# Seven half-row buffers, quartered key loads, a projection in three buffers and a new slot table, in a kernel of two attention branches

## The chip, the core and the metric

One core of one Trainium2 chip. Five engines run their own instruction streams in order and meet only at semaphores: TensorE (PE; its weight loads are listed as PEld), VectorE (DVE), ScalarE (ACT), GpSimd (POOL) and SyncE (SP), which here issues all transfers. The metric is the device time of one execution in microseconds (us).

## The reference, cut to what matters

The input is x, 4096 rows of 256. It is layer-normalised, and two branches work on the result; the output is x plus both.

```
q, k, v = yat(x, w) = (x@w)^2 / (|x|^2 + |w|^2 - 2 x@w + eps), plus bias, times scale     # branch 1
for each of 16 heads of width 16:
    s = q @ k.T                                    # 4096 x 4096
    w = softmax(s*s / (|q|^2 + |k|^2 - 2*s*s + eps))
    out = w @ v;     then out @ wo + bo
for each of 2 layers (2048-row sequences of windows of 128 rows, 8 heads of width 64):  # branch 2
    qkv = shift(x) @ wqkv;  l2norm, rotary;  attention over this window and the last;  x += o @ wo
    h = layernorm(shift(x));  a, g = split(h @ w1 + b1);  x += (a * gelu(g)) @ w2 + b2
```

## The kernel before

There are three phases; every engine waits at the end of a phase for all of it.

**Phase 1, the projection** (functions `*_project`). It normalises x and turns it. Then come the values: 32 tiles of 128 rows, each a matmul on PE, a square on ACT, the denominator on DVE (L292, an addition of the row's norm in L295, a reciprocal in L298), and quotient, scale and bias on POOL. Then come queries and keys, in 32 blocks of 128 features by 512 rows (`BLOCKS`; two buffers). A block is a matmul (L455), square and distance base on ACT (L377, L381), then on DVE the denominator (L320), a reciprocal (L323), the quotient (L330) and bias and scale (L332). The result y is split into three bf16 parts that add up to it: ACT rounds the high part (L408), POOL takes the rest (L248), ACT rounds the middle part (L394), POOL takes the low part (L242). SP stores a block as eight transfers of 128 KB (L201), one for each of the eight part pairs of which a score is made (`Q_PARTS`, `K_PARTS`), and for every second block 512 KB of values (L194). ACT starts the high part of block k only when the stores of block k-2 have landed.

**Phase 2, both branches at once.** Branch 1 (`*_attend`) counts *steps*: 8 steps are one row, that is 128 queries of one head against 4096 keys, and one step is a piece of 512 keys. With 16 heads of 32 rows there are 4096 steps. Four pieces are a half row. A piece m goes through these stations, and each engine has its own order for them, written out by step number `st`:

- PE makes scores (L631) at step m-14 (`SCORES`), from a stack of eight 16-row parts; ACT squares them (L699) into the half row's buffer, and makes the denominators of every fourth piece itself (L707).
- POOL makes the other denominators (L843) and multiplies them in pairs, quads and octs (`products`, L849 to L855), two half rows ahead of DVE.
- DVE inverts the octs (L758), works back through quads and pairs (L765, L775) to the weights and their running maximum (L785), at step m; after a row it splits the maximum (L796, L798).
- PE turns that maximum into a row (L639) at `ROW`, 9 steps after the row's first piece; ACT copies it (L710). PE turns piece m (L645) and subtracts the maximum (L649) at step m+10 (`TURN`), ACT takes the exponential (L716), PE weighs the values (L660) at m+12.

Scores and turned pieces share three PSUM banks in a fixed order (`SLOT`). The squares of 3 whole rows (`NW`), six half rows, are held. The keys of a head (1 MB) lie in one of two buffers, loaded by one transfer a head ahead (`load_head`); a row's queries are one transfer of 32 KB (`load_q`).

Branch 2 (`*_ffn`) is a generator on each engine: every step calls it once at its end, after branch 1's work of that step. 64 steps are a *window*, and 64 windows make two layers of 32. A table gives each piece of a window its slot 0 to 63 per engine. PE, ACT, DVE and POOL reach a slot at different times, as their own streams get there. The slots that matter below: x is turned at PE's slot 0 (L1049); the second layer norm goes from DVE's statistics (`DVE_STATS`) over POOL's factors to ACT's slot 7 (L1318); its result hT is copied by ACT at slot 10 (L1331), and PE's `gates` (L1173) wait for it at 11; ACT keeps the gates (L1344), and PE's `last_gates` wait for the first four of those. The second half of the window's scores has its maximum taken by DVE at slot 40 (L1407, then L1412), and ACT takes exponentials of it (L1301) at slots 40 and 41.

**Phase 3** (`*_finish`) multiplies by wo and adds. It isn't changed.

Of the kernel before, what the change touches and what calls it, by code (L numbers as in the profile page):

```python
# [134 lines left out]
PARTS_STORED = 16 * NB  # L135


def project_tensors(nc, ctx):
    def sb(name, shape, dt=F32):
# [11 lines left out]
         "dd": sb("dist_base", [P, 2, G]), "dsq": sb("dot_sq", [P, 2, G]), "den": sb("dist", [P, 2, G]),  # L151
         "y": sb("yat", [P, 2, G]), "ysq": sb("yat_sq", [P, 2, G]), "r1": sb("split_rest", [P, 2, G]),
         "parts": [sb(f"part{i}", [P, 2, G], BF16) for i in range(3)],
# [8 lines left out]
PROJECT_SEMS = """weights xn_stored values_stored parts0_stored parts1_stored  # L162
    stats agg var normed power w_sums bv_scaled v_den v_dist v_inv den inv y0 y nsum norms_kept
    w_squares x_norm xT v_sq x_sq dot_sq dist_base high mid y_sq
    w_sums_ps x_turned v_dot dot x_sums norm_ps
    sel rstd unit v_ones v_y0 v_scaled v_done rest0 low"""


def sp_project(sp, dram, t, s, xload):
# [18 lines left out]
    part_order = {"q": Q_PARTS, "k": K_PARTS}  # L188
    sp.wait_ge(s["v_done"], T)
    sp.wait_ge(s["v_ones"], 1)  # L190
    for k in range(NBLK + 1):
# [4 lines left out]
        if k:  # L196
            g, i, n, c = BLOCKS[k - 1]
            b = (k - 1) % 2
            sp.wait_ge(s["low"], k)
            for blk, part in enumerate(part_order[n]):  # L200
                sp.dma_start(dram[n + "stack"][c * HPC:(c + 1) * HPC, blk * DH:(blk + 1) * DH, g * G:(g + 1) * G],  # L201
                             t["parts"][part][:, b, :]).then_inc(s[f"parts{b}_stored"], 16)


def pool_project(pool, t, s, keep):
    sel, y, den, dsq, vaug, parts, r1 = (t[k] for k in ("sel", "y", "den", "dsq", "vaug", "parts", "r1"))
    pool.memset(sel[:, :], 1.0).then_inc(s["sel"], 1)
# [28 lines left out]
    for k in range(NBLK + 1):
        if k:
            b = (k - 1) % 2
            pool.wait_ge(s["mid"], k)
            if k >= 3:  # L240
                pool.wait_ge(s[f"parts{b}_stored"], PARTS_STORED * ((k - 1) // 2))
            pool.tensor_tensor(parts[2][:, b, :], r1[:, b, :], parts[1][:, b, :], ALU.subtract).then_inc(s["low"], 1)  # L242
        if k < NBLK:
            b = k % 2
            pool.wait_ge(s["high"], k + 1)
            if k >= 2:
                pool.wait_ge(s["low"], k - 1)
# [1552 lines left out]
```

## Time and profile before

| | us |
|---|---|
| three runs | 8431.64, 8434.32, 8434.32 (median 8434.32) |
| the profiled execution | 8437.41 |
| its span, first to last instruction | 8435.7 |
| phase 1 | 0 to 425 |
| phase 2 | 425 to 8340 |
| phase 3 | 8340 to 8435.7 |

Busy shares of the span: PE 90%, DVE 88%, POOL 85%, ACT 79%, PEld 58%. Busy means that an instruction ran; a PE that is busy need not be at its peak. A wait is idle time of an engine ahead of an instruction, put down to what ended it; "issue" is a wait for which the profile shows no releaser. PEclk is the granted clock of PE as a share of full speed, 0.50 being 1.2 GHz and 1.00 2.4 GHz.

### The profile page before, as it was taken

What the parts mean: (1) busy time and instruction counts of PE and PEld (TensorE: products, weight loads), DVE (VectorE), ACT (ScalarE), POOL (GpSimd) and SP (SyncE); (2) the same over time, 40 slices, a digit from 0 to 9 for tenths busy, and PEclk for the clock granted to TensorE, in tenths of its full rate; (3) what the DMA queues carried; (4) which work ended last, traced back from release to release, by engine and by line L of the source; (5) the groups of instructions that cost most, each with busy time, mean ns of one, the idle gap of its engine ahead of it and who ended that gap; (6) DMA issues with size and microseconds to landing.
All of it is one profiled execution on the core that took longest, in us unless ns stands there. A gap on an engine that the chain in (4) does not pass through costs nothing.

```text
span 8435.7 us, 190473 instructions
## 1 busy us (share of the span) xinstructions
PE 7588.8 (90%) x70400; PEld 4898.4 (58%) x70400; DVE 7407.1 (88%) x11015; ACT 6651.4 (79%) x13815; POOL 7174.6 (85%) x6846
## 2 busy tenths in 40 slices
PE   6579999999999999999999999999999999999998
PEld 3245556556556655655655566565555656555555
DVE  7679889988988998898898899889989888988986
ACT  2378888888888888888888888888888888888885
POOL 4388888888888888888888888888888888888885
PEclk7689999999999999999999999999999999999999
DMA  3610000000000000000000000000000000000002
GB/s 84 160 44 7 15 7 15 8 6 16 7 15 7 15 7 6 15 8 15 7 18 24 8 15 8 15 7 7 15 7 15 7 15 7 7 15 7 8 6 86
DMA packets 311172, 160.64 MB, mean 19 GB/s; under 512 B 219534, under 2 KB 305124, under 8 KB 308196
## 3 DMA queue, kind: packets, MB, share of 16 engines
q1 hardware_dynamic: 310244, 148.46, 6.4%
q8 instruction: 559, 9.16, 0.5%
q14 instruction: 369, 3.02, 0.1%
HBM read 85.48 MB, written 62.91 MB: 18 GB/s over the span
## 4 chain that ended last, share of the span: by engine, by line
PE 27%; POOL 22%; DVE 21%; issue 16%; ACT 12%; DMA 0%; SPq 0%; DVEq 0%; POOLq 0%; ACTq 0%
DVE weights L785 9%; PE rotating_ps L645 8%; POOL pair L849 6%; DVE inverse_ps L775 5%; ACT weights_T L716 4%; POOL weights L843 4%; PE second_ps L1173 4%; PE rotating_ps L649 3%; POOL quad L851 3%; PE out_ps L660 3%; PE rotating_ps L631 3%; ACT weights L699 2%; POOL oct L855 2%; DVE f_top L1407 2%; DVE f_ntop L1412 2%
## 5 line engine op out<-in xcount | busy, mean ns | idle before, releaser
L716 ACT ACTIVATE weights_T<-rotating_ps 128x512 f32<-128x512 f32 x4096 | 2511.3, 613 | 1209.0 <-PE rotating_ps L649 1191.1
L699 ACT ACTIVATE weights<-rotating_ps,score_unit 128x512 f32<-128x512 f32 x4096 | 2895.8, 707 | 35.3 <-PE rotating_ps L631 35.3
L849 POOL TENSOR_TENSOR pair<-weights 128x1024 f32<-128x1024 f32 x1024 | 2423.1, 2366 | 485.6 <-issue 315.2
L645 PE MATMUL rotating_ps<-ident,weights 128*128 128x128 f32 x16384 | 2611.0, 282 | 241.1 <-ACT top_row L710 128.8
L645 PEld LDWEIGHTS rotating_ps<-ident,weights 128*128 128x128 f32 x16384 | 1876.4, 145 | 888.4 <-ACT weights_T L716 243.5
L758 DVE RECIPROCAL inverse_ps<-oct 128x256 f32<-128x256 f32 x1024 | 1802.7, 1760 | 386.5 <-POOL oct L855 311.7
L785 DVE CUSTOM_DVE_ANT_1 weights<-weights,inverse_ps,row_top 128x1024 f32<-128x1024 f32 x1536 | 1898.4, 1236 | 14.3 <-issue 0.7
L631 PE MATMUL rotating_ps<-k_stack,q_stack 128*128 128x512 bf16 x4096 | 1586.3, 388 | 217.8 <-ACT weights_T L716 184.5
L843 POOL TENSOR_SCALAR weights<-weights 128x1536 f32<-128x1536 f32 x1024 | 1508.9, 1474 | 94.7 <-ACT weights L699 8.9
L649 PE MATMUL rotating_ps<-top_row,minus_ones 128*128 128x512 bf16 x4096 | 1569.2, 383 | 0.0
L775 DVE TENSOR_TENSOR inverse_ps<-inverse_ps,pair 128x512 f32<-128x512 f32 x2048 | 1427.3, 697 | 125.0 <-DVE row_top L785 2.9
L851 POOL TENSOR_TENSOR quad<-pair 128x512 f32<-128x512 f32 x1024 | 1304.9, 1274 | 80.3
L660 PE MATMUL out_ps<-weights_T,head_values 128*32 128x128 f32 x32768 | 1328.2, 280 | 0.4 <-ACT out_T L720 0.4
L660 PEld LDWEIGHTS out_ps<-weights_T,head_values 128*32 128x32 f32 x32768 | 775.2, 109 | 703.3 <-issue 444.3
L631 PEld LDWEIGHTS rotating_ps<-k_stack,q_stack 128*128 128x128 bf16 x4096 | 398.8, 97 | 769.6 <-ACT weights_T L716 612.9
L765 DVE TENSOR_TENSOR inverse_ps<-inverse_ps,quad 128x512 f32<-128x512 f32 x1024 | 716.7, 700 | 111.8 <-DVE row_top L785 6.2
L855 POOL TENSOR_TENSOR oct<-quad 128x256 f32<-128x256 f32 x1024 | 745.9, 728 | 80.3
L707 ACT ACTIVATE weights<-weights,pole 128x512 f32<-128x512 f32 x1024 | 763.3, 745 | 0.0
L785 DVE CUSTOM_DVE_ANT_1 weights<-weights,inverse_ps 128x1024 f32<-128x1024 f32 x512 | 623.5, 1218 | 13.0
L1173 PE MATMUL second_ps<-f_sim,f_w 128*128 128x128 f32 (+1 forms) x3072 | 424.0, 281 | 85.5 <-ACT f_sim L1331 58.2
L1173 PEld LDWEIGHTS second_ps<-f_sim,f_w 128*128 128x128 f32 (+1 forms) x3072 | 375.0, 180 | 190.4 <-ACT f_sim L1331 75.4
L649 PEld LDWEIGHTS rotating_ps<-top_row,minus_ones 128*128 128x128 bf16 x4096 | 404.0, 99 | 0.0
(215 smaller groups left out, 8030.6 us busy)
## 6 DMA issues: line engine op xcount, KB each, us to landing
scratch_qstack<-part SPq DMA_DIRECT2D x128, 128.0 KB
scratch_kstack<-part SPq DMA_DIRECT2D x128, 128.0 KB
k_stack<-scratch_kstack SPq DMA_DIRECT2D x16, 1024.0 KB, 5.1
q_stack<-scratch_qstack SPq DMA_DIRECT2D x512, 32.0 KB, 1.8
scratch_values<-values SPq DMA_DIRECT2D x16, 512.0 KB, 7.3
head_values<-scratch_values SPq DMA_DIRECT2D x16, 512.0 KB, 6.0
f_rope_in<-in_rope SPq DMA_DIRECT2D x64, 128.0 KB, 2.2
x_tiles<-in_x SPq DMA_DIRECT2D x8, 512.0 KB, 7.5
```

Source lines behind the costliest of these rows:

```text
L631: pe.matmul(out[:, :], qst[n % 4][:, :], kst[h % 2][:, j * G:(j + 1) * G], start=True, stop=True).then_inc(s["filled"], 1)
L645: pe.matmul(out[:, j * P:(j + 1) * P], w[n % NW][:, c * P:(c + 1) * P], const["ident"][:, :], start=(j == 0), stop=False, is_transpose=Tru ...
L649: pe.matmul(out[:, :].rearrange("p (j q) -> p j q", j=4), t["minus"][:, :], t["mrow"][n % 2][:, :].unsqueeze(1).broadcast_to([P, 4, P]), s ...
L660: mm = pe.matmul(ops[j * VW:(j + 1) * VW, 0:P], va[(n // NT) % 2][:, keys, :], pt[m % NPT][:, j * P:(j + 1) * P], start=(g == 0), stop=(g ...
L699: act.activation(w[n % NW][:, j * G:(j + 1) * G], bank(("S", 8 * n + j))[:, :], ACT.Square, scale=keep["unit"][:, tile, h:h + 1]).then_inc ...
L716: act.activation(pt[m % NPT][:, :], bank(("T", m))[:, :], ACT.Exp).then_inc(s["emptied"], 1)
L758: dve.reciprocal(inv[k % 2][:, 0:Q8], p8[k % 2][:, :]).then_inc(s["oct_inv"], 1)
L775: dve.tensor_tensor(inv[k % 2][:, :], inv[(k + 1) % 2][:, :], other, ALU.mult).then_inc(s["pair_inv"], 1)
L785: dve.tensor_tensor_reduce(d, d, inv[k % 2][:, :].unsqueeze(1).broadcast_to([P, 2, Q4]), 0.5 * POLE * SHRINK, top[:, n % 4, at - 1:at] if ...
L843: pool.tensor_scalar(d[:, 0:HALF - G], d[:, 0:HALF - G], -1.5 * SHRINK, POLE * SHRINK, ALU.mult, ALU.add).then_inc(s["denoms"], 1)
L849: pool.tensor_tensor(pair[:, :], d[:, 0:Q2], d[:, Q2:HALF], ALU.mult).then_inc(s["pairs"], 1)
L851: pool.tensor_tensor(quad[:, :], pair[:, 0:Q4], pair[:, Q4:Q2], ALU.mult).then_inc(s["quads"], 1)
```

## The change

Four edits, one diff.

Projection: stores of a block are three transfers, one for each part, and the score stacks are put together from them when they are loaded. Three buffers take the place of two for parts, squares and distance bases; the values have four PSUM banks. For the values, ACT adds the row's norm to the weight norms ahead of DVE and takes the scale from POOL. For the blocks, the quotient goes from DVE to POOL, bias and scale to ACT, which writes y and the high part from the same input. The squares' sums over a head, eight half-width matmul records a block, become one matmul with the select matrix as weights, and a turn every four blocks.

Half rows: the squares are held in seven buffers of half a row; scores are made 16 steps ahead, and `ROW`, `TURN`, `WEIGH`, `TAKE_OUT` and `FOLD` come two steps later.

Keys: one buffer in place of two. Each quarter (1024 keys) is loaded by three transfers, of 48, 48 and 32 partitions, when the last row of the head before has made its scores from it. A row's queries are eight transfers of 4 KB. Values have a semaphore of their own.

Slots: the table of branch 2 gets new numbers.

```diff
-Q_PARTS = (0, 0, 1, 1, 0, 2, 1, 2)
-K_PARTS = (0, 1, 0, 1, 2, 0, 2, 1)
+Q_PARTS = (0, 0, 0, 1, 1, 1, 2, 2)
+K_PARTS = (0, 1, 2, 0, 1, 2, 0, 1)
...
-PARTS_STORED = 16 * NB
+PARTS = 3
+PARTS_STORED = 16 * PARTS
...
 # sp_project, each block
-            for blk, part in enumerate(part_order[n]):
-                sp.dma_start(dram[n + "stack"][c * HPC:(c + 1) * HPC, blk * DH:(blk + 1) * DH, g * G:(g + 1) * G],
+            for part in range(PARTS):
+                sp.dma_start(dram[n + "stack"][c * HPC:(c + 1) * HPC, part * DH:(part + 1) * DH, g * G:(g + 1) * G],
                              t["parts"][part][:, b, :]).then_inc(s[f"parts{b}_stored"], 16)
...
 # pool_project, after the values
+    def quotient(k):
+        b = k % 2
+        pool.wait_ge(s["inv"], k + 1)
+        pool.tensor_tensor(dsq[:, k % 3, :], dsq[:, k % 3, :], den[:, b, :], ALU.mult).then_inc(s["y0"], 1)
...
+    for k in range(NBLK + 2):
         if k < NBLK:
+            quotient(k)
+        if 1 <= k <= NBLK:
+            rest(k - 1)
+        if k >= 2:
+            low(k - 2)
...
 # dve_project, values, then blocks
-        dve.tensor_scalar(den[:, b, 0:D], den[:, b, 0:D], t["xsq"][:, i:i + 1], None,
-                          ALU.add).then_inc(s["v_dist"], 1)
...
-        dve.tensor_tensor(y[:, b, :], dsq[:, b, :], den[:, b, :], ALU.mult).then_inc(s["y0"], 1)
-        dve.wait_ge(s["y0"], k + 1)
-        dve.tensor_scalar(y[:, b, :], y[:, b, :], t["bcol"][n][:, c:c + 1], scale[:, i:i + 1],
-                          ALU.add, ALU.mult).then_inc(s["y"], 1)
...
 # act_project, blocks
+    def finish(k):
...
+        if k >= 3:
+            act.wait_ge(s[f"parts{k % 3}_stored"], PARTS_STORED * (k // 3))
...
+        act.activation(y[:, b, :], dsq[:, k % 3, :], ACT.Identity, bias=bias, scale=scale).then_inc(s["y"], 1)
+        act.activation(parts[0][:, k % 3, :], dsq[:, k % 3, :], ACT.Identity, bias=bias, scale=scale).then_inc(s["high"], 1)
...
+    for k in range(NBLK):
+        if k + 2 < NBLK:
+            squares(k + 2)
+        finish(k)
         if k:
             split_mid(k - 1)
+        norms(k)
...
 # phase 2
-NW = 3
+NW = 7
+KEYS = 2 * G
+K_LOADS = 16 * 3
-SCORES = 14
-ROW, TURN, WEIGH = 9, 10, 12
-TAKE_OUT, FOLD = 20, 21
+SCORES = 16
+ROW, TURN, WEIGH = 11, 12, 14
+TAKE_OUT, FOLD = 22, 23
...
 def half_row(t, k):
-    n, u = divmod(k, 2)
-    return t["w"][n % NW][:, u * HALF:(u + 1) * HALF]
+    return t["w"][k % NW]
...
 # sp_attend
+    def load_keys(h, c):
+        cols = slice(c * KEYS, (c + 1) * KEYS)
+        if h:
+            sp.wait_ge(s["filled"], SLOT["S", 8 * (NT * h - 1) + 2 * c + 1] + 1)
...
+        for blk in range(0, NB, 3):
+            rows = min(3, NB - blk) * DH
+            sp.dma_start(t["kst"][blk * DH:blk * DH + rows, cols],
+                         dram["kstack"][h, 0:rows, cols]).then_inc(s[f"k_loaded{c % 2}"], 16)
...
     def load_q(n):
...
+        for blk, part in enumerate(Q_PARTS):
+            sp.dma_start(t["qst"][n % 4][blk * DH:(blk + 1) * DH, :],
+                         dram["qstack"][h, part * DH:(part + 1) * DH,
+                                        i * P:(i + 1) * P]).then_inc(s[f"q_loaded{n % 4}"], 16)
...
+        row, j = divmod(st + SCORES - 1, 8)
+        if row < N and row % NT == NT - 1 and row // NT + 1 < H and j % 2:
+            load_keys(row // NT + 1, j // 2)
...
 # branch 2
-PE_X_TURN, PE_K_DOT, PE_Q_DOT, PE_V_DOT, PE_Q_TURN, PE_K_TURN = 0, 4, 8, 16, 23, 25
-PE_SIMS, PE_S_TURN, PE_PV, PE_O_TURN, PE_WO = (28, 36), (44, 48), (52, 54), 58, 60
-PE_SHIFT, PE_H_TURN, PE_GATES, PE_LAST_GATES, PE_UP, PE_LAST_UP, PE_DOWN = 1, 9, (11, 12), 14, 16, 20, (21, 24)
+PE_X_TURN, PE_K_DOT, PE_Q_DOT, PE_V_DOT, PE_Q_TURN, PE_K_TURN = 0, 4, 9, 17, 23, 25
+PE_SIMS, PE_S_TURN, PE_PV, PE_O_TURN, PE_WO = (28, 36), (44, 46), (50, 52), 57, 61
+PE_SHIFT, PE_H_TURN, PE_GATES, PE_LAST_GATES, PE_UP, PE_LAST_UP, PE_DOWN = 1, 10, (12, 13), 15, 17, 20, (21, 24)
 ACT_XT, ACT_K, ACT_Q, ACT_V, ACT_QT, ACT_KT = 1, 5, 9, 18, 24, 26
-ACT_EXPS, ACT_ST, ACT_OT = ((32, 33), (40, 41)), (45, 49), 59
-ACT_NORM, ACT_HT, ACT_GATES, ACT_LAST_GATES, ACT_GELU = 7, 10, 13, 15, 16
-DVE_SSQ, DVE_TOPS, DVE_SUMS, DVE_SCALE, DVE_X1 = 13, (32, 40), 45, 58, 63
-DVE_STATS, DVE_GATE, DVE_LAST_GATE, DVE_X2 = 4, 20, 22, 27
-POOL_SEAM, POOL_ROPE, POOL_NORMS, POOL_Q, POOL_K = 0, 2, (14, 15), (16, 17, 18), (19, 20, 21, 22)
+ACT_EXPS, ACT_ST, ACT_OT = ((34, 35), (41, 42)), (44, 47), 59
+ACT_NORM, ACT_HT, ACT_GATES, ACT_LAST_GATES, ACT_GELU = 7, 10, 15, 15, 16
+DVE_SSQ, DVE_TOPS, DVE_SUMS, DVE_SCALE, DVE_X1 = 10, (33, 40), 45, 56, 63
+DVE_STATS, DVE_GATE, DVE_LAST_GATE, DVE_X2 = 3, 20, 23, 27
+POOL_SEAM, POOL_ROPE, POOL_NORMS, POOL_Q, POOL_K = 0, 2, (14, 15), (14, 17, 18), (19, 20, 21, 22)
```

## Rows read from the trace of the kernel before

**Rows 1.** Busy time by stage: stretch, its length, busy us of each engine, PEclk, DMA share.

```profile
56.50:142.00 85.50, 61.01 (x124) 34.49 (x122) 83.02 (x95) 12.99 (x33) 71.42 (x91) 0.53 0.00 0
142.00:408.50 266.50, 164.23 (x416) 85.16 (x416) 183.69 (x147) 95.35 (x167) 79.96 (x70) 0.67 0.60 154
451.00:8340.00 7889.00, 7266.09 (x69289) 4708.82 (x69288) 7063.29 (x10562) 6479.98 (x13447) 6953.31 (x6569) 0.99 0.04 11
```

**Rows 2.** The source line that opens each window of branch 2.

```profile
L1049 PE MATMUL second_ps<-ident,f_x x128: 272/273/474, 450.6 to 8223.9; 128*128 128x128 f32 x128
```

**Rows 3.** Waits of PE, 1000 to 8000 us: total us, times, longest.

```profile
PE rotating_ps L631 <- ACT weights_T L716: 163.9, 428, 0.7
PE rotating_ps L645 <- ACT top_row L710: 116.0, 112, 2.1
...
PE second_ps L1173 <- ACT f_sim L1331: 52.4, 57, 0.9
...
PE second_ps L1173 <- ACT f_sim L1344: 22.6, 56, 0.7
...
PE rotating_ps L639 <- DVE top_parts L798: 1.3, 1, 1.3
```

**Rows 4.** Waits of ACT in the same stretch.

```profile
ACT f_sim L1301 <- DVE f_ntop L1412: 90.2, 56, 1.8
ACT f_hn L1318 <- POOL f_ln_mean L1564: 38.6, 57, 1.0
```

**Rows 5.** Waits of DVE in the same stretch.

```profile
DVE inverse_ps L758 <- POOL oct L855: 237.9, 155, 2.1
DVE f_sim L1448 <- PE second_ps L1173: 105.3, 76, 2.7
```

**Rows 6.** Waits of POOL in the same stretch.

```profile
POOL pair L849 <- issue: 288.3, 172, 3.4
POOL pair L849 <- POOL weights L843: 99.3, 163, 1.0
```

**Rows 7.** Timeline of POOL and of ACT: start, us, line, idle before.

```profile
4122.01 2.37 POOL L849 TENSOR_TENSOR pair<-weights 128x1024 f32<-128x1024 f32 x1 [3.00 <-issue]
...
4121.11 0.76 ACT L707 ACTIVATE weights<-weights,pole 128x512 f32<-128x512 f32 x1
```

**Rows 8.** Timeline at slot 40 of one window: POOL, DVE, PE.

```profile
4105.20 2.35 POOL L849 TENSOR_TENSOR pair<-weights 128x1024 f32<-128x1024 f32 x1
...
4105.77 1.80 DVE L1412 SCALAR_TENSOR_TENSOR f_ntop<-f_top,f_rinv 128x4 f32<-128x4 f32 x1
...
4109.02 0.66 PE L645 MATMUL rotating_ps<-ident,weights 128*128 128x128 f32 x4 [1.99 <-ACT top_row L710]
```

**Rows 9.** Busy time in the 2 us that follow there (columns as in Rows 1).

```profile
4113.00:4115.00 2.00, 2.00 (x15) 1.25 (x8) 1.93 (x3) 1.00 (x3) 2.00 (x1) 0.50 0.00 0
```

**Rows 10.** Groups of phase 1: count, busy us, mean ns, idle before.

```profile
L323 DVE RECIPROCAL dist<-dist 128x512 f32<-128x512 f32 x32 | 107.3, 3353 | 1.1
...
L242 POOL TENSOR_TENSOR part<-split_rest,part 128x512 bf16<-128x512 f32 x32 | 37.1, 1160 | 51.2 <-ACT part L394 51.2
...
L320 DVE SCALAR_TENSOR_TENSOR dist<-p_ps,dist_base 128x512 f32<-128x512 f32 x32 | 22.0, 687 | 58.8 <-ACT dist_base L381 58.8
...
L295 DVE TENSOR_SCALAR dist<-dist,x_norms 128x256 f32<-128x256 f32 x32 | 20.2, 630 | 1.1
L408 ACT ACTIVATE part<-yat 128x512 bf16<-128x512 f32 x32 | 20.1, 629 | 145.1 <-DMA scratch_kstack<-part 86.1 <-DMA scratch_qstack<-part 52.1 <-DVE yat L332 7.0
```

**Rows 11.** Timeline of PE in the blocks, at either clock.

```profile
160.38 3.76 PE L455 MATMUL p_ps<-xn_T,w_q 128*128 128x512 f32 x4
...
165.26 1.96 PE L455 MATMUL p_ps<-xn_T,w_q 128*128 128x512 f32 x4
```

**Rows 12.** Timeline of SP's queue: sixteen stores of parts.

```profile
400.98 11.98 SPq L201 DMA_DIRECT2D scratch_kstack<-part  x16
```

**Rows 13.** The page's transfers: count, KB each, median us to landing.

```profile
q_stack<-scratch_qstack SPq DMA_DIRECT2D x512, 32.0 KB, 1.8
```

More of the change, by code:

```diff
@@ L150, in project_tensors @@
          "xsq": sb("x_norms", [P, T]), "sq_junk": sb("sq_junk", [P, 2, D]), "xsq_T": sb("xsq_T", [P, DC, G]),
[L151 removed]
+         "dd": sb("dist_base", [P, 3, G]), "dsq": sb("dot_sq", [P, 3, G]), "den": sb("dist", [P, 2, G]),
          "y": sb("yat", [P, 2, G]), "ysq": sb("yat_sq", [P, 2, G]), "r1": sb("split_rest", [P, 2, G]),
[L153 removed]
+         "parts": [sb(f"part{i}", [P, 3, G], BF16) for i in range(3)],
          "vaug": sb("values", [P, T, H, VW]),
@@ L159, in project_tensors @@
     return t
[L162 to L166, printed above, removed]
+PROJECT_SEMS = """weights xn_stored values_stored parts0_stored parts1_stored parts2_stored
+    stats normed power w_sums v_den v_inv den inv nsum
+    w_squares x_norm xT v_sq v_dist v_scaled x_sq dot_sq dist_base y high mid y_sq
+    w_sums_ps x_turned v_dot dot x_sums norm_ps sums_taken sums_turned
+    sel rstd unit v_y0 v_done y0 rest0 low"""
 def sp_project(sp, dram, t, s, xload):
@@ L236, in pool_project @@
[L236 to L242, printed above, removed]
-        if k < NBLK:
[L244 to L247, printed above, removed]
-            pool.tensor_tensor(r1[:, b, :], y[:, b, :], parts[0][:, b, :], ALU.subtract).then_inc(s["rest0"], 1)
+        pool.tensor_tensor(y[:, b, 0:D], dsq[:, i % 3, 0:D], den[:, b, 0:D], ALU.mult).then_inc(s["v_y0"], 1)
@@ new lines, in pool_project, with rest @@
+        if i:
+            add_bias(i - 1)
+    add_bias(T - 1)
+    def quotient(k):
+        b = k % 2
+        pool.wait_ge(s["inv"], k + 1)
+        pool.tensor_tensor(dsq[:, k % 3, :], dsq[:, k % 3, :], den[:, b, :], ALU.mult).then_inc(s["y0"], 1)
+    def rest(k):
+        b = k % 2
+        pool.wait_ge(s["y"], k + 1)
+        pool.wait_ge(s["high"], k + 1)
+        if k >= 2:
+            pool.wait_ge(s["low"], k - 1)
+        pool.tensor_tensor(r1[:, b, :], y[:, b, :], parts[0][:, k % 3, :], ALU.subtract).then_inc(s["rest0"], 1)
@@ L467, in x_sums @@
             for kc in range(DC):
-                mm = pe.matmul(ps[2][:, :], ones[:, :], t["xsq_T"][:, kc, :], start=(kc == 0), stop=(kc == DC - 1))
+                mm = pe.matmul(ps[2 + g % 2][:, :], ones[:, :], t["xsq_T"][:, kc, :], start=(kc == 0), stop=(kc == DC - 1))
             mm.then_inc(s["x_sums"], 1)
@@ L504, in after_project @@
     eng.wait_ge(s["values_stored"], 16 * H)
-    eng.wait_ge(s["parts0_stored"], PARTS_STORED * (NBLK // 2))
-    eng.wait_ge(s["parts1_stored"], PARTS_STORED * (NBLK // 2))
+    for b in range(3):
+        eng.wait_ge(s[f"parts{b}_stored"], PARTS_STORED * ((NBLK + 2 - b) // 3))
 NT = T
@@ L549, in bank @@
         return ctx.enter_context(nc.psum_tensor(name + "_ps", [P, G], F32))
-    return {"kst": [sb(f"k_stack{i}", [P, S], BF16) for i in range(2)],
+    return {"kst": sb("k_stack", [P, S], BF16),
             "qst": [sb(f"q_stack{i}", [P, P], BF16) for i in range(4)],
@@ L556, in attend_tensors @@
             "p8": [sb(f"oct{i}", [P, Q8]) for i in range(2)],
-            "w": [sb(f"weights{i}", [P, S]) for i in range(NW)],
+            "w": [sb(f"weights{i}", [P, HALF]) for i in range(NW)],
             "pt": [sb(f"weights_T{i}", [P, G]) for i in range(NPT)],
@@ L655, in weigh @@
         pe.wait_ge(s["emptied"], SLOT["T", m] + 1)
+        if g == 0 and n % NT == 0:
+            pe.wait_ge(s["v_loaded"], 16 * (n // NT + 1))
         if g == 0 and n:
```

269 lines of the change are left out of this document (156 added, 113 removed).

## The prediction

> **What bounds the kernel now.** The first view is the busy time by stage. Of the 8437.4 us of the profiled execution (3.1 above the median of the runs), phase 2 holds some 7889 and the query and key blocks 266.5 [rows 1]. A window of phase 2 takes (8223.9 - 450.6) / 63 = 123.4 us, and there are 7889 / 123.4 = 63.9 of them [rows 2]. The second view is the waits of each engine over 7000 us of phase 2; a total there grows by 7889 / 7000 = 1.127 over the whole phase. The reader should look for the engine that waits for nothing but its neighbour. PE waited for the row maximum once, for 1.3 us; all its other listed waits end with ACT [rows 3], and ACT's largest outside waits are for DVE and POOL (90.2 and 38.6) [rows 4]. DVE waits 343 us, for POOL and PE [rows 5]. POOL waits 388 us, 288 of them without a named releaser [rows 6]; the third view, the timeline, names it: POOL starts 0.14 us after ACT's L707 ended (4121.11 + 0.76 = 4121.87; 4122.01) [rows 7]. So PE and ACT, tied by three banks, set the pace, and DVE and POOL have 4.9 and 5.5% to spare. The fourth view is one place in each window. DVE's L1412 ends late, at 4107.57; ACT, in order, waits for it ahead of its exponentials, copies the row of maxima late, and PE stands still for 1.99 us [rows 8]. After that PE ran at the lower clock, 0.50 granted (1.2 GHz) [rows 9].
>
> **Values.** L295 goes from DVE: 20.2 us [rows 10]. DVE was busy 83.0 of that stretch's 85.5 us, so the stretch becomes 65.3. PE's 61.0 busy at clock 0.53, POOL's less than 71.4 (its scaling goes) and ACT's 13.0 plus 64 instructions of at most 0.63 (53 in all) fit [rows 1, 10]. Ends: -20, and 0 if PE, which fits least easily, keeps its gaps. I take -20.
>
> **Blocks.** 266.5 / 32 = 8.33 us a block, while ACT waits 138 us for stores [rows 1, 10]. The loop: the high part of block k+2 waits for the stores of block k. High part, rest, middle and low part take 0.63 + 1.16 + 0.63 + 1.16 = 3.6 (the rest priced as the low part) [rows 10]; two blocks take 16.7, so the low part's end to the landing of its eight stores is D = 13.1. In the new order the high part of block k+3 waits for the stores of k, whose low part follows the rest of k+1: two blocks take y and high part (1.26), rest and low part (2.32) and D. D is 3/8 of 13.1 = 4.9 by transfers, or 640 / 1280 KB of it = 6.5 with the values' share in it. So a block takes (3.6 + 4.9) / 2 = 4.2 to (3.6 + 6.5) / 2 = 5.1. DVE alone needs 0.69 + 3.35, with up to 0.35 for copies of sums: 4.4; POOL's three products 3.5; ACT's six activations 3.8. PE's record count falls from some 4 + 1 + (eight short) to 4 + 1 + 2 full ones: 3.4 us at full clock, 6.6 at half, from 1.96 and 3.76 for four [rows 11]. I take 4.9, nearest the loop, because DVE at 4.4 is close beneath and jitter adds; PE, busier than now, should mostly be granted its full clock. 32 x 4.9 + 9 to fill = 166: -100. Ends: 4.4 gives -117, PE at half clock -46.
>
> **Start of phase 2.** A transfer takes SP 11.98 / 16 = 0.75 us to issue [rows 12]. Eleven must be issued for the first score instead of three, and 37 instead of five stand ahead of branch 2's loads: 32 x 0.75 = 24 us later, but PE's first window step now starts 25 us after the phase [rows 2]. Ends 0 and +24; I take +6, the eight more ahead of the first score.
>
> **Loads in steady state.** A row's eight query transfers hold SP's queue for 6 us of each 15.4 (8 steps of 123.4 / 64 = 1.93); a query transfer lands in 1.8 [rows 12, 13]. They are asked for nearly three rows ahead. The one key buffer adds a wait on PE with all later scores, turns and branch 2's matmuls behind it; but a quarter is asked for 7 steps (13.5 us) before its next use, more than even the old D. Cover for both: the scores already made. I take 0; the upper end is a rival below.
> The Trainium skill, in "DMA: Bandwidth & Descriptors", section "Rules for kernel authors", speaks against this edit: many small transfers should be joined, since under 64 KB one pays mostly overhead. Here the number to hold against it is 1.8 us for 32 KB [rows 13]; by the rule 4 KB would take nearly as long each, which the lead of three rows hides as well.
>
> **Half rows and slots.** PE doesn't wait for DVE's maxima, so two more steps of room there buy nothing by themselves. Two more steps between square and denominators do: 3.9 us against POOL's longest wait of 3.4 [rows 6], so POOL, and DVE behind it, get earlier against PE and ACT. The terms:
> (a) the stall at slot 40: PE's wait of 116.0 becomes 131 over the phase [rows 3]. ACT's exponentials come one step (1.93) after DVE's maxima instead of in the same slot, against a longest wait of 1.8 [rows 4]: all of it goes. The half clock behind it goes too: the granted mean of 0.99 [rows 1] leaves 1% of 7889 = 79 (40 to 118 by its rounding).
> (b) hT: PE's gates come at 12 with ACT's copy still at 10; the wait for L1331, 52.4, becomes 59 [rows 3].
> (c) DVE's statistics one slot earlier, with POOL earlier: ACT's 38.6 goes [rows 4], and I pass half of it to PE, 22.
> (d) against: `last_gates` and both of ACT's keeps now share slot 15. PE gets there with its step done and must wait while ACT does its exponential, its square and four keeps. That wait was 22.6 / 56.7 = 0.4 a window [rows 3]; I bound the new one by nothing and by the stall of 1.99 [rows 8], and take the middle, 1.2: 64 x 1.2 = +77.
> Net: -131 - 79 - 59 - 22 + 77 = -214, a window of 120.0. What is late next is PE behind ACT's table loads (in L631's wait for L716, 163.9, which nothing here touches) [rows 3], with DVE and POOL close: without any wait they would need 123.4 x 0.951 = 117.4 and 116.6.
> On (a) a row and a rule differ in what follows. L1412, four elements wide, lasted 1.80 us and ended at 4107.57, with POOL's product at 4107.55 [rows 8]. The Trainium skill, "SBUF - State Buffer", section "SBUF: two separate sides", says that of GpSimd and a VectorE instruction with two SBUF inputs whoever starts first holds their shared port for its whole instruction and the other fully blocks; the trace agrees. By that rule an earlier DVE still meets a POOL product of up to 2.35, a step of 1.93 leaves 0.4, and (a) shrinks by 64 x 0.4 = 27, to a total of 8133 by the same sum.
>
> **Sum.** 8437.4 - 20 - 100 + 6 - 214 = 8109 by the profiled execution's clock; 3.1 less for the median: 8106.
>
> **Rivals.**
> 1. The room helps nobody: PE and ACT keep their pace, the stall of slot 40 leaves but comes back at slots 9, 15 and 44, where PE and ACT now share a slot. For it: PE waits for ACT alone [rows 3]. Against: most of these are waits of ACT for PE. Phase 2 unchanged: 8434.3 - 114 = 8320. Chance 0.20.
> 2. Further than forecast: (d) costs nothing and DVE sets the pace: its waits go, 343 x 1.127 = 386, giving 8320 - 386 = 7934. For it: DVE is busy to 90%. Against: PE's remaining waits on ACT. Chance 0.10.
> 3. Slower: the hand-over at slot 15. ACT's keeps, gelu and its table loads stand together there; PE idles 2 us as at slot 40 and is granted the lower clock after it, at 2 us more as half of the 4 us behind rows 8 and 9, while the stall at slot 40 stays because L1412 still meets POOL. 64 x 4 = 256: 8576. It decides from 114 / 64 = 1.8 us a window of net loss. For it: ACT is given four more activations in a tight stretch. Against: the keep wait is 0.7 at most now [rows 3]. Chance 0.06.
> 4. The loads don't keep up: after SP was held for x1 and for x2 (twice a window) a row's eight issues come when PE wants them, 6 us each: 64 x 12 = 768, thus 9088; even a sixth of it eats the gain in phase 1. Against: 8 to 16 steps of lead. Chance 0.02.
> Otherwise, 0.62, the forecast, whose own range is 8000 to 8235: (d) from nothing to twice its price (+-77), (a) to (c) half gone at the upper end, the blocks from -117 to -46.
>
> **How the numbers follow.** The predicted time is the forecast's. The range 7985 to 8330 leaves out most of rival 2 and all of 3 and 4 (0.07 and 0.08) and the upper edge of rival 1. A measurement of this kernel tells 0.2%, 17 us, from no change; forecast and rivals 1 and 2 lie below that: 0.92; the edge between rivals 1 and 3: 0.02; slower: 0.06.
>
> **What would show it.** Blocks: the stage from first to last L455 some 100 us shorter, ACT's wait for stores far below 138, DVE's reciprocal the densest; wrong if PE stays at 0.50 there. Phase 2: the source line of the window's start at 120 us intervals; L645's wait for L710 near zero; POOL's wait ahead of L849 gone; L1173's wait for L1344 up to 1.2 a window. Wrong if the windows stay at 123, if L631 waits for queries or keys, or if PE's wait for L796's maxima shows that DVE has become the pace.

## The result, and the profile after

The changed kernel takes 8214.66 us (median of four runs, 8198.90 to 8223.89), against 8434.32 before: ratio 0.9738, interval [0.9721, 0.9755]. That is faster, as forecast, and inside the range; but the forecast was 8106, so 109 us of the gain did not come. The profiled execution took 8223.89 us (span 8222.4), 213.5 less than before's 8437.41. All profiles below are of such single executions. One execution of gates14, below, took 9834.03 us at a granted clock of 0.70, against 0.99 in its others, and is in no ratio.

Busy time by stage of the changed kernel, columns as in [rows 1]: values, blocks, phase 2 from its first window step to its end.

```profile
56.50:123.00 66.50, 41.11 (x125) 25.06 (x124) 65.09 (x64) 36.80 (x94) 43.03 (x61) 0.86 0.00 0
123.00:292.00 169.00, 124.43 (x255) 35.63 (x253) 131.76 (x81) 123.23 (x201) 114.84 (x99) 0.88 0.59 121
...
337.00:8127.00 7790.00, 7123.18 (x68205) 4801.11 (x69286) 7031.22 (x10566) 6502.82 (x13444) 6954.90 (x6569) 0.98 0.05 11
```

The values took 66.5 us instead of 85.5, the blocks 169.0 instead of 266.5. The line that opens each window, beside [rows 2]:

```profile
L1141 PE MATMUL second_ps<-ident,f_x x128: 272/273/476, 337.0 to 8013.1; 128*128 128x128 f32 x128
```

The first window opens 113.6 us earlier (450.6 to 337.0), and a window takes (8013.1 - 337.0) / 63 = 121.84 us instead of 123.4. So phase 1 and the start gave 113.6 and phase 2 some 99. The granted clock of phase 2 went down, 0.99 to 0.98 (0.991 to 0.985 by the trace's record of it over the 64 windows), where the forecast had it rise.

Waits of PE over the same 7000 us as [rows 3]:

```profile
PE rotating_ps L736 <- ACT weights_T L808: 222.3, 401, 1.4
PE second_ps L1265 <- ACT f_sim L1436: 92.5, 57, 1.6
PE rotating_ps L731 <- ACT weights L792: 76.8, 157, 0.6
PE second_ps L1196 <- ACT f_sim L1393: 61.9, 58, 1.1
PE rotating_ps L723 <- ACT weights_T L808: 29.8, 117, 0.4
PE rotating_ps L736 <- ACT top_row L802: 17.5, 100, 0.2
```

L736 is the turn (L645 before), L723 the scores (L631), L1265 the gates (L1173), L1196 the mask ahead of branch 2's scores (L1104). The hT wait (52.4) is gone and the one for the row of maxima fell from 116.0 to 17.5. But `last_gates` now wait 92.5 for the keeps (22.6 before), the mask waits 61.9 for ACT's exponentials, and L736's wait for L808 is 222.3, where before there was

```profile
PE rotating_ps L645 <- ACT weights_T L716: 93.7, 283, 0.7
```

A caution: a quarter of the records of L723 are missing here (the page lists 3015 of 4096), as in the other changed kernels but spread and three_q. The time of a missing one shows as a wait of the next instruction. Here that is mostly L731: gates14 lists 92.1 us for it, and three_q, which is gates14 but for its loads and has all records, only

```profile
PE rotating_ps L730 <- ACT weights L791: 32.9, 176, 0.2
```

So much of the 76.8 is no wait. The waits of L736, L1265 and L1196 hold none of them, but for 0.6 us.

Waits of ACT, of DVE and of POOL over the same stretch:

```profile
ACT f_sim L1436 <- PE second_ps L1265: 96.6, 57, 2.3
...
DVE f_ssq L1488 <- ACT f_shared L1370: 170.5, 56, 3.5
...
DVE inverse_ps L850 <- POOL oct L947: 1.1, 2, 0.7
...
POOL pair L941 <- issue: 129.3, 101, 2.5
POOL pair L941 <- POOL weights L935: 113.8, 178, 1.0
POOL pair L941 <- ACT weights L799: 92.2, 79, 2.5
```

ACT's waits for DVE's L1412 (90.2) and for POOL's factors (38.6) [rows 4] no longer appear; DVE's wait for POOL's octs, 237.9 before, is 1.1. DVE does run earlier, as forecast: a row's maxima are ready 8.1 us (median over the trace) ahead of PE's turn of them instead of 1.8, and the two steps of offset are only 3.8 of the gain. It now waits for ACT instead, at its new slot 10 (170.5). POOL gained less: its waits ahead of the pairs are some 337 us in all, where they were some 391, and part of what had no named releaser before is put down to ACT's denominators (L799). The forecast had expected these waits gone. PE got less from all this than forecast, and the timeline of slot 15 shows one reason: PE, then ACT.

```profile
4019.72 0.40 PE L760 MATMUL rotating_ps<-fold,out_T 128*128 128x17 f32 x2
4021.74 1.72 PE L1265 MATMUL second_ps<-f_sim,f_w 128*128 128x128 f32 x8 [1.62 <-ACT f_sim L1436]
4023.39 1.12 PE L736 MATMUL rotating_ps<-ident,weights 128*128 128x128 f32 x4
...
4020.50 1.18 ACT L1436 ACTIVATE f_sim<-second_ps,f_b 128x128 f32<-128x128 f32 x4
4023.49 0.37 ACT L1436 ACTIVATE f_sim<-second_ps,f_b 128x128 f32<-128x128 f32 x1 [1.81 <-PE second_ps L1265]
```

PE is idle 1.62 us for the four keeps; then ACT is idle 1.81 us for the product that PE could only now make; the next turn takes 1.12 us instead of 0.66, since PE is at the lower clock:

```profile
4023.40:4025.10 1.70, 1.70 (x7) 1.22 (x7) 1.60 (x2) 0.69 (x3) 1.62 (x2) 0.50 0.00 0
```

The other reason is in the timeline of slots 41 and 42 of that window, again PE and then ACT:

```profile
4076.70 0.94 PE L736 MATMUL rotating_ps<-ident,weights 128*128 128x128 f32 x4 [1.35 <-ACT weights_T L808]
...
4074.94 0.58 ACT L1393 ACTIVATE f_sim<-second_ps,f_ntop,f_rinv 128x256 f32<-128x256 f32 x1
...
4076.02 0.62 ACT L808 ACTIVATE weights_T<-rotating_ps 128x512 f32<-128x512 f32 x1
```

ACT's first group of exponentials of branch 2 there starts without a wait. But ACT's next exponential of branch 1 (L808), which must empty the bank that PE wants, starts only behind that group, 1.1 us later; PE stands still for 1.35 us, where it was 1.99 before [rows 8].

### The profile page after: what moved, and what is told of

Same layout as the page of the kernel before. It is cut to its first block, busy times and chain, and to the rows that moved or that the text cites. A ratio compares the mean times of both kernels' runs of the same rounds, so it can differ in the third digit from the quotient of the medians.

```text
span 8222.4 us, 192799 instructions
## 1 busy us (share of the span) xinstructions
PE 7384.7 (90%) x69159; PEld 4930.0 (60%) x70240; DVE 7304.3 (89%) x10921; ACT 6727.9 (82%) x13911; POOL 7182.5 (87%) x6847
## 4 chain that ended last, share of the span: by engine, by line
PE 69%; ACT 22%; issue 4%; POOL 1%; DMA 1%; DVE 1%; SPq 1%; ACTq 0%; DVEq 0%; POOLq 0%
PE rotating_ps L736 21%; PE out_ps L753 11%; PE rotating_ps L740 9%; ACT weights_T L808 8%; PE rotating_ps L723 6%; PE second_ps L1265 5%; ACT weights L792 4%; PE second_ps L1148 4%; ACT f_sim L1393 3%; PE second_ps L1227 3%; PE second_ps L1306 2%; PE second_ps L1203 2%; PE rotating_ps L760 2%; PE second_ps L1244 1%; ACT weights L799 1%
## 5 line engine op out<-in xcount | busy, mean ns | idle before, releaser
L808 ACT ACTIVATE weights_T<-rotating_ps 128x512 f32<-128x512 f32 x4096 | 2499.6, 610 | 1090.3 <-PE rotating_ps L740 1055.7
L736 PE MATMUL rotating_ps<-ident,weights 128*128 128x128 f32 x16384 | 2619.9, 283 | 288.5 <-ACT weights_T L808 246.1
L736 PEld LDWEIGHTS rotating_ps<-ident,weights 128*128 128x128 f32 x16384 | 1882.1, 143 | 914.9 <-ACT weights_T L808 433.3
L723 PE MATMUL rotating_ps<-k_stack,q_stack 128*128 128x512 bf16 x3015 | 1170.7, 389 | 72.9 <-ACT weights_T L808 32.9
L799 ACT ACTIVATE weights<-weights,pole 128x512 f32<-128x512 f32 x1024 | 754.1, 736 | 0.0
L723 PEld LDWEIGHTS rotating_ps<-k_stack,q_stack 128*128 128x128 bf16 x4096 | 401.5, 98 | 554.9 <-ACT weights_T L808 385.2
L1265 PE MATMUL second_ps<-f_sim,f_w 128*128 128x128 f32 (+1 forms) x3072 | 443.5, 289 | 107.6 <-ACT f_sim L1436 103.6
L1265 PEld LDWEIGHTS second_ps<-f_sim,f_w 128*128 128x128 f32 (+1 forms) x3072 | 384.7, 183 | 190.3 <-ACT f_sim L1436 109.8
```

Of the source, the lines that this page charges most:

```text
L723: pe.matmul(out[:, :], qst[n % 4][:, :], kst[:, j * G:(j + 1) * G], start=True, stop=True).then_inc(s["filled"], 1)
L736: pe.matmul(out[:, j * P:(j + 1) * P], score_piece(t, 8 * n + g)[:, j * P:(j + 1) * P], const["ident"][:, :], start=(j == 0), stop=False, ...
L808: act.activation(pt[m % NPT][:, :], bank(("T", m))[:, :], ACT.Exp).then_inc(s["emptied"], 1)
```

## The experiments

Each was timed beside the kernel before on the same chip; chips differ a little, so kernels are compared by their ratios. Stretches are those at the lower clock, counted in the trace's record of the granted clock over 58 windows; the window is worked out from the line of x's turn, as above.

| kernel | median us | ratio to before, interval | window us | stretches |
|---|---|---|---|---|
| before | 8434.32 | 1 | 123.4 | 33 |
| changed | 8214.66 | 0.9738 [0.9721, 0.9755] | 121.84 | 55 |
| gates14 | 8093.99 | 0.9584 [0.9571, 0.9598] | 119.82 | 6 |
| fill | 8184.63 | 0.9694 [0.9681, 0.9708] | 121.25 | 5 |
| v15 | 8216.41 | 0.9732 [0.9718, 0.9745] | 121.77 | 41 |
| old_both | 8335.32 | 0.9869 [0.9856, 0.9883] | 123.57 | 39 |
| old_slots | 8388.21 | 0.9933 [0.9921, 0.9946] | 124.48 | 87 |
| old_half | 8705.88 | 1.0312 [1.0298, 1.0326] | 129.42 | 115 |
| exps40 | 8311.67 | 0.9844 [0.9830, 0.9857] | 123.23 | 66 |
| sims37 | 8082.04 | 0.9573 [0.9560, 0.9586] | 119.70 | 7 |
| spread | 8149.16 | 0.9662 [0.9649, 0.9676] | 120.74 | 10 |
| three_q | 8091.93 | 0.9592 [0.9579, 0.9605] | 119.78 | 5 |

By their place in the window, 26 of before's 33 stretches stand behind the stall of slot 40. Of the changed kernel's 55, 42 stand behind slot 15 and 13 behind slot 42.

**The keeps one slot earlier (gates14).**

```diff
-ACT_NORM, ACT_HT, ACT_GATES, ACT_LAST_GATES, ACT_GELU = 7, 10, 15, 15, 16
+ACT_NORM, ACT_HT, ACT_GATES, ACT_LAST_GATES, ACT_GELU = 7, 10, 14, 15, 16
```

> The changed kernel with ACT's first four keeps moved from slot 15 to slot 14; nothing else. Theory A (PE sets the pace; what the change failed to give was lost at slot 15, where PE waits 1.62 us a window for the keeps and is granted half its clock after it in 41 of 58 windows, some 1.3 us each): the wait falls to 0.4 or less, the half-clock stretches at slot 15 go, 64 x (1.22 + 0.93) = 138 us less, 8077 us (8050 to 8120). Theory B (DVE and POOL, 116 us a window without waits, hold the windows; the wait only moves to another slot): 8190 to 8215.

8094: 1.5% less than the changed kernel, and theory A's number within 17 us. PE's wait at `last_gates` falls to a third (0.48 us each, a little above theory A's 0.4), none of the low stretches is left behind slot 15, and phase 2's granted clock is 1.00:

```profile
PE second_ps L1265 <- ACT f_sim L1436: 28.1, 58, 0.5
```

```profile
337.00:7995.00 7658.00, 7040.14 (x68209) 4750.28 (x69289) 7136.75 (x10559) 6498.53 (x13442) 6953.77 (x6568) 1.00 0.05 12
```

So one slot number held some 130 us back ((0.9738 - 0.9584) x 8434). The keeps start a step earlier, and both sides of the hand-over get short: PE's wait is 0.48 us in the timeline, and ACT's ahead of its last keeps 0.23 instead of 1.81:

```profile
3955.35 1.27 PE L1265 MATMUL second_ps<-f_sim,f_w 128*128 128x128 f32 x8 [0.48 <-ACT f_sim L1436]
...
3956.66 0.37 ACT L1436 ACTIVATE f_sim<-second_ps,f_b 128x128 f32<-128x128 f32 x1 [0.23 <-PE second_ps L1265]
```

**The clock by itself (fill).**

```diff
+FILL = 5
...
     def last_gates(j):
+        if j + 1 < NWIN:
+            pe.wait_ge(s["qk_squared"], 2 * (j + 1) + 2)
+            for r in range(FILL):
+                up(ps[0], r % PER, 1, r % PER)
         pe.wait_ge(s["gates_kept"], NFC * j + PER)
```

A call of `up` is two matmuls; what these write is never read.

> The changed kernel with ten useless matmuls of PE (some 1.45 us, into a bank that is free then) ahead of the wait at slot 15: PE is as late as before, but not idle. It parts the price of the wait from that of the clock. If the lower clock comes from the idle stretch and costs 0.93 us a window: no half clock at slot 15, 64 x 0.93 = 60 us less, 8155 us. If the lower clock costs nothing there (the time is caught up behind ACT): 8215. If the matmuls get in ACT's way: above 8225.

Useless work made the kernel faster: (0.9738 - 0.9694) x 8434 = 37 us, between the two forecasts; the windows, 121.84 and 121.25, say the same. The hand-over is as late as before (ACT waits 102.3 us for it instead of 96.6), but no wait of PE ahead of it is listed, and the stretches fell from 55 to 5:

```profile
ACT f_sim L1441 <- PE second_ps L1266: 102.3, 57, 1.8
```

```profile
337.00:8090.00 7753.00, 7185.36 (x69462) 4889.01 (x70606) 7060.71 (x10565) 6508.62 (x13445) 6964.60 (x6567) 1.00 0.05 11
```

Those behind slot 42 fell too, from 13 to 5, though PE's wait there was not touched. That prices one at 37 / (50 x 64 / 58) = 0.67 us, below the 0.93 that I had expected. It is a rough estimate: the two intervals allow 11 to 62 us for the 37, so 0.2 to 1.1 for one. That the rest of PE's slowness is hidden behind ACT is a reading, not shown.

**PE's needed work in the same place (v15).**

```diff
-PE_X_TURN, PE_K_DOT, PE_Q_DOT, PE_V_DOT, PE_Q_TURN, PE_K_TURN = 0, 4, 9, 17, 23, 25
+PE_X_TURN, PE_K_DOT, PE_Q_DOT, PE_V_DOT, PE_Q_TURN, PE_K_TURN = 0, 4, 9, 15, 23, 25
```

> The changed kernel with PE's product for the values (2 us of needed work) moved from slot 17 to slot 15, ahead of the wait for ACT's keeps: the wait is filled with work that has to be done anyway. A: the idle 1.62 us and the half clock after it go, as when the keeps were moved: 8080 to 8115. Rival (ACT is what is late after slot 15, so PE only waits elsewhere): 8180 or more, as with the useless matmuls.

A miss: nothing was gained (0.9732 against 0.9738), as the rival had it. PE's wait at `last_gates` is no longer among its listed waits, but one at the row of maxima grew from 76.8 to 189.1 (both lists lack the same records), and the low clock moved there with it, all 41 stretches:

```profile
PE rotating_ps L736 <- ACT weights_T L808: 219.2, 402, 1.4
PE rotating_ps L731 <- ACT weights L792: 189.1, 173, 2.3
```

I read it so: ACT is what is late there, since its last two keeps and its gelu come after `last_gates`. Work put ahead of the hand-over fills PE and delays ACT; an earlier keep (gates14) shortens the chain. The runs show that the wait moved, not this reason for it.

**Half rows and slots apart (old_both, old_slots, old_half).** All three have the new projection and loads. The first has before's half rows and slots, the second the new half rows with before's slots, the third the reverse.

```diff
-NW = 7
-SCORES = 16
-ROW, TURN, WEIGH = 11, 12, 14
-TAKE_OUT, FOLD = 22, 23
+NW = 6
+SCORES = 14
+ROW, TURN, WEIGH = 9, 10, 12
+TAKE_OUT, FOLD = 20, 21
```

> The changed kernel with the half rows (six buffers, scores 14 steps ahead, and the other offsets) and the slot table of before: what is left of the change is the projection and the loads in parts. By the prediction's steps phase 1 gives 114 us and the loads cost nothing: 8320 us, windows of 123.4 us. Rival (eight query transfers or the single key buffer hold PE): 8350 or more, and waits of the scores' line for loads.

> The changed kernel with the slot table of before: projection, loads and the half rows stay new. Theory A: the half rows alone let DVE run ahead, so the stall behind the maxima of slot 40 (2 us a window) goes, and there is no crowded slot 15: 8320 - 131 - about 20 to 45 of clock = 8145 to 8190. Rival (the half rows give nothing by themselves, only the slots do): 8320.

> The changed kernel with six half rows and the offsets of before, and the new slot table: the fourth cell beside the run with both old (8335), the one with old slots (8388) and the changed kernel (8215). If the table was laid out for the new offsets (A): the wait at slot 15 is there, and ACT's denominators fall on 34 and 42, beside its exponentials, so the table alone gives nothing: 8335 to 8420. Rival (the table gives the gain by itself, the half rows nothing): 8215 or less.

The first came out near the forecast: beside its own 8442.29 for the kernel before it gave 107 us where phase 1 and the start are worth 114; its window is some 0.2 us longer. The other two missed, both slower than any number that I had given, and refute "half rows alone" and "slots alone": with the old slots the new half rows cost 53 us more than with the old half rows, and the new slots with old half rows make the kernel 3.1% slower than before. Old slots show why, at slots 40 to 42, PE and then ACT:

```profile
4150.19 0.39 PE L723 MATMUL rotating_ps<-k_stack,q_stack 128*128 128x512 bf16 x1 [1.00 <-ACT weights_T L808]
4150.77 0.23 PE L731 MATMUL rotating_ps<-identity_bf,top_parts 128*128 128x128 bf16 x1 [0.19 <-ACT weights L792]
4152.35 0.66 PE L736 MATMUL rotating_ps<-ident,weights 128*128 128x128 f32 x4 [1.35 <-ACT weights_T L808]
...
4147.83 0.72 ACT L799 ACTIVATE weights<-weights,pole 128x512 f32<-128x512 f32 x1
4148.44 0.57 ACT L1393 ACTIVATE f_sim<-second_ps,f_ntop,f_rinv 128x256 f32<-128x256 f32 x1
```

No wait for DVE is left: ACT goes from its squares to its denominators (L799) to the exponentials. Scores 16 steps ahead instead of 14 moved ACT's denominators from steps 38, 42, ... to 40, 44, ..., onto the exponentials of slots 32 and 40; PE then waits 1.00 + 1.35 us for its banks. The trace has the same wait of 1.35 us behind the first group, from slot 32, in all 58 windows, and 42 of the 87 low stretches stand behind it.

**That collision alone (exps40).**

```diff
-ACT_EXPS, ACT_ST, ACT_OT = ((34, 35), (41, 42)), (44, 47), 59
+ACT_EXPS, ACT_ST, ACT_OT = ((34, 35), (40, 41)), (44, 47), 59
```

> The changed kernel with ACT's second group of exponentials one slot earlier, at 40 and 41, as before the change. With scores 16 steps ahead ACT's own denominators (0.72 us) fall on steps 40 and 44 instead of 38 and 42. Theory A (PE's stall behind these exponentials is ACT's own burst, no longer DVE's maxima): they now stand behind the denominators of step 40, PE waits some 1.0 us more ahead of slot 42 as in the run with the old slots, 64 us and some clock more: 8270 to 8310. Rival (the maxima are early, so earlier exponentials only help or do nothing): 8130 to 8215.

As theory A had it: 8312, or 8303 by its ratio. PE's wait at the row of maxima, 76.8 in the changed kernel (both lists lack the same records), became

```profile
PE rotating_ps L731 <- ACT weights L792: 145.7, 160, 1.6
```

One slot earlier, right behind the denominators, costs (0.9844 - 0.9738) x 8434 = 89 us. The low clock is in that price: 53 stretches now stand behind slot 42 instead of 13, and 13 behind slot 15 instead of 42.

**Two tries to go further (sims37, spread).** The first is gates14 with PE's second scores of branch 2 a slot later; the second is that with ACT's second group of exponentials apart.

```diff
-PE_SIMS, PE_S_TURN, PE_PV, PE_O_TURN, PE_WO = (28, 36), (44, 46), (50, 52), 57, 61
+PE_SIMS, PE_S_TURN, PE_PV, PE_O_TURN, PE_WO = (28, 37), (44, 46), (50, 52), 57, 61    # sims37
+PE_SIMS, PE_S_TURN, PE_PV, PE_O_TURN, PE_WO = (28, 37), (45, 47), (50, 52), 57, 61    # spread
-ACT_EXPS, ACT_ST, ACT_OT = ((34, 35), (41, 42)), (44, 47), 59
+ACT_EXPS, ACT_ST, ACT_OT = ((34, 35), (41, 43)), (45, 48), 59                         # spread
```

> The kernel with the keeps at slot 14 and besides PE's second half of the scores of branch 2 at slot 37 instead of 36, where PE waits 1.07 us a window for ACT's exponentials. If PE still sets the pace at 119.84 us a window: 0.5 to 1.07 us less, 8094 - 32 to 68 = 8026 to 8062. If DVE (which there waits only some 2 us a window) has become the pace: 8085 to 8100.

> The kernel with the keeps at slot 14 and PE's second scores at slot 37, and besides ACT's second group of exponentials at slots 41 and 43 instead of 41 and 42 (PE's turns of them and ACT's copies one slot later). If PE's 1.34 us ahead of slot 42 come from two bursts of four activations in neighbouring steps, a free step between them takes 0.6 to 1.0 us of it: 64 x 0.6 to 1.0 = 38 to 64 us less than 8082, 8018 to 8044. Rival (ACT is late by the sum of its work around there, wherever it stands, as at slots 15 to 18 when PE's product was moved): 8070 to 8095.

Both missed. In sims37 the mask's wait (63.0 in gates14) is gone, but the scores' wait for ACT went from 30.4 to the 72.2 below; the intervals of the two overlap, so no gain is shown. In spread the wait ahead of slot 42 stayed at 1.35 us with a single group before it, so two neighbouring groups are not its cause, and the scores' wait is larger again (second line; three_q, with all its records as spread has, lists 30.6); it is slower by its interval.

```profile
PE rotating_ps L723 <- ACT weights_T L808: 72.2, 178, 0.7
```

```profile
PE rotating_ps L723 <- ACT weights_T L808: 141.6, 275, 1.0
```

Spread's timeline shows where that wait came from, ACT and then PE:

```profile
4050.77 0.72 ACT L799 ACTIVATE weights<-weights,pole 128x512 f32<-128x512 f32 x1
4051.39 1.08 ACT L1400 ACTIVATE f_shared<-second_ps 128x512 f32<-128x512 f32 x2
4052.34 0.61 ACT L808 ACTIVATE weights_T<-rotating_ps 128x512 f32<-128x512 f32 x1
...
4053.01 0.39 PE L723 MATMUL rotating_ps<-k_stack,q_stack 128*128 128x512 bf16 x1 [0.88 <-ACT weights_T L808]
```

Its two copies (L1400) moved from slot 47 to 48, right behind ACT's denominators of that step. Waits of this kind, 0.9 us in 57 of 58 windows, are most of the 1.04 us by which a window is longer than in sims37. It is the collision of exps40 once more, at another slot, and it hides whatever the parting of the groups may have given elsewhere.

**The small transfers (three_q).** The parts' order is swapped between queries and keys, so that a row's queries come in three transfers.

```diff
-        for blk, part in enumerate(Q_PARTS):
-            sp.dma_start(t["qst"][n % 4][blk * DH:(blk + 1) * DH, :],
-                         dram["qstack"][h, part * DH:(part + 1) * DH,
-                                        i * P:(i + 1) * P]).then_inc(s[f"q_loaded{n % 4}"], 16)
+        for blk in range(0, NB, 3):
+            rows = min(3, NB - blk) * DH
+            sp.dma_start(t["qst"][n % 4][blk * DH:blk * DH + rows, :],
+                         dram["qstack"][h, 0:rows, i * P:(i + 1) * P]).then_inc(s[f"q_loaded{n % 4}"], 16)
```

> The kernel with the keeps at slot 14, with the order of the parts swapped between queries and keys: a row's queries come in three transfers instead of eight, a quarter of keys (once in 32 rows) in eight instead of three. The products are the same. If the eight small transfers a row cost nothing in phase 2, as forecast: 8094, at most 6 us less from the start of the phase. If SP's issuing or the transfers' landing holds PE somewhere: 0.2% or more less, 8075 or below.

8092 against gates14's 8094, with overlapping intervals of the ratios (0.9592 and 0.9584): the eight transfers cost nothing that can be measured. The changed kernel's page has them at

```profile
q_stack<-scratch_qstack SPq DMA_DIRECT2D x4096, 4.0 KB, 1.6
```

beside 1.8 us for 32 KB [rows 13]. The Trainium skill, in "DMA: Bandwidth & Descriptors", section "Rules for kernel authors", holds such small transfers to be mostly overhead; the trace agrees (an eighth of the bytes, nearly the same time), and here it is hidden by a lead of rows.

## Why the prediction was right, and where it was not

**Values and blocks.** Forecast -20 and -100 as wholes; measured 85.5 - 66.5 = 19 and 266.5 - 169.0 = 97.5, or 5.0 us a block for the forecast 4.9, with the forecast's 9 us to fill. DVE is the densest engine in both (65.1 of 66.5; 131.8 of 169.0, reciprocals most of it). The blocks' number is closer than its reason: 4.9 was taken from the loop through the stores, and that loop hardly held ACT any more (16.7 us, where it was 138). What stands beside DVE's work is mostly its waits for ACT, 26.2 us in eight places:

```profile
ACT yat L452 <- DMA scratch_qstack<-part: 11.1, 9, 1.6
ACT yat L452 <- DMA scratch_kstack<-part: 5.6, 7, 2.5
...
DVE dist L348 <- ACT dist_base L424: 26.2, 8, 7.6
```

**Start and loads.** Forecast +6 and 0. The window of the first turn opens 28 us after phase 2 begins (309, where SP issues its first load) instead of 25.6: +2.4. SP issued the small transfers faster than the 0.75 us each of the working, eight of them in 3.58 us:

```profile
309.37 3.58 SPq L677 DMA_DIRECT2D q_stack<-scratch_qstack  x8
```

That the loads cost nothing is shown by three_q and old_both's window of 123.57. Together phase 1 and start: forecast -114, measured -113.6.

**Phase 2.** Forecast -214, measured 64 x (123.4 - 121.84) = some -99. By terms:
- (a), the stall at slot 40. Its reason, DVE's late maxima, was right and went: they end 3.2 us or more ahead of ACT's second group of exponentials in each of the 58 windows. But ACT's exponentials themselves hold PE there: where 52 of the 58 windows had some 1.99 us, all 58 now have some 1.35, at slot 42. So only some 28 of the 131 us went. "All of it goes" failed, because it took the whole stall for ACT's wait for DVE and put ACT's own exponentials at nothing; and moving the scores by two steps moves ACT's denominators against every slot, a step that the working did not contain (old_slots, exps40).
- (a), by the other reading, in which an earlier DVE still meets a POOL product and 0.4 us a window stays. The four-element instruction still lasts up to 2.25 us (1.83 before), but ACT has no listed wait for it, so those 27 us did not come:

```profile
L1504 DVE SCALAR_TENSOR_TENSOR f_ntop<-f_top,f_rinv x128: 161/476/2253, 401.7 to 8089.9; 128x4 f32<-128x4 f32 x128
```

- (a), the clock. The forecast took the half clock to go with the stall (-79). It did so by half (26 stretches behind slot 40 before, 13 behind slot 42 after), and 42 new ones came behind slot 15: 33 became 55. At 0.67 us each, fill's rough price, before's were worth 33 x 64 / 58 x 0.67 = 24 us in all, not 79, and the change is 22 x 64 / 58 x 0.67 = +16. By this estimate the clock is 95 of the 115 us missing in phase 2, the largest miss. The rounding of the mean of 0.99 did little to it (the record has 0.991); the term took all time at half speed for lost time, half of it, and did not see a new idle place make new stretches. Rival 3's 2 us for a stretch fails in the same way.
- (b), hT: the wait of 52.4 is gone, as forecast.
- (c), the statistics: ACT's wait of 38.6 is gone; its share for PE was not measured apart.
- (d), the hand-over at slot 15: forecast a wait of 1.2 us, +77. Measured 1.62 us, and as a difference of the two totals (92.5 - 22.6) x 7790 / 7000 = +78. That the price met is luck: the wait was a third longer than forecast, but the forecast charged it whole and not its rise over the 0.4 that was there before; and the middle between nothing and 1.99 is 1.0, not 1.2. What hangs on the wait was not in the term: ACT idles after it for 1.81 us, and PE's clock falls. Taken together the slot cost the 130 us that gates14 gave back. That is rival 3's mechanism at half its price of 256 us, beside the forecast's gains instead of in their place.
- New, and in no term: the mask waits for exponentials that now come two slots later (61.9). About half of it stands in place of a wait of 0.71 us that the scores (L631) had at that slot before. As new are gains from an earlier DVE and POOL: PE's waits for POOL ahead of the key turn and for DVE ahead of the output turn, 26.9 and 18.1 before, are no longer listed.
- What the forecast called next, L631's wait for L716 (163.9), did not stay: L723's is 29.8. But L736's wait for the same line rose from 93.7 to 222.3, so PE waits as long for ACT's exponentials as before (252 for 258 us), at the turns instead of at the scores. And of the 163.9 only some 30 had stood at slot 19, just behind the table loads (slots 16 to 18); the rest was spread over the window.

Leaving out the clock, phase 2's stalls gave some 99 + 16 = 115 us where the terms summed to 135: nearly right as a sum, by errors of both signs. The 115 is a remainder by fill's rough price, not a sum of measured terms.

**The range.** 8215 lies in it, but that says little of phase 2: its upper end, 8330, would have held a phase 2 without any gain (8320). And the ends of the forecast's own range, 8000 to 8235, don't follow from the terms beside it: (d) at twice its price, (a) to (c) half gone and the blocks at -46 add up to 8106 + 77 + 146 + 54 = 8383.

**Rivals.** 1 (the room helps nobody, 8320) is out as a whole, but its reason, shared slots giving the stall back, is what happened to half the gain. 2 needs PE out of the way: in gates14 and sims37 DVE's window without waits comes near (below). 4 is out by three_q. gates14's window of 119.82 is the forecast's 120.0, but not by the forecast's terms: the stall at slot 42 is still there.

## What to carry to other kernels

When one engine waits for another in the same slot and the other then waits for it, moving needed work into the first wait gained nothing here (v15), and filler only what the clock gave back (fill): the part that the second engine can do early has to move. When a pipeline's offset changes, list every instruction tied to the offset on every engine, and lay it against the other work's slots again. And price a lower clock by a run that takes its stretches away, not from the mean granted clock, which counts all time at half speed as half lost.

## What the runs showed of the hardware

- Matmuls whose results nobody reads made the kernel 37 us faster, by keeping PE from standing idle ahead of a wait: the low stretches fell from 55 to 5, and the granted clock of phase 2 rose from 0.98 to 1.00.
- A transfer of 4 KB lands in 1.6 us, one of 32 KB in 1.8.
- With PE's stalls reduced, DVE becomes nearly the pace. In gates14 DVE's largest waits are the two below, beside ones of 9.7 and less; all its listed waits are 130 of 7000 us, and without them a window would take 119.82 x (1 - 130 / 7000) = 117.6 us (an estimate), as the forecast's 117.4 had it.

```profile
DVE f_ssq L1488 <- ACT f_shared L1370: 57.9, 54, 2.6
DVE inverse_ps L850 <- POOL oct L947: 49.8, 44, 1.8
```

What stays open: what would take away the 1.35 us ahead of slot 42, which stayed when the two groups were parted (spread); and why the new slots with the old half rows cost 5.9 us a window over old_both, of which no part was tried alone. Its trace has DVE waiting 352.2 us in 7000, up to 6.6 at a time, for ACT's L1370 at the new slot 10 (none is listed in old_both), and 115 low stretches.
